# New orders of work on all five engines of a fused graph and attention kernel

### What is the reference?

```python
for _ in range(3):
    a_in = einsum('nm,bmd->bnd', in_mat, h)      # both matrices are adj
    a_out = einsum('nm,bmd->bnd', out_mat, h)
    av = concatenate([a_in, a_out], axis=-1)
    z = sigmoid(lin(av, w3_w, w3_b) + lin(h, u3_w, u3_b))
    r = sigmoid(lin(av, w4_w, w4_b) + lin(h, u3_w, u3_b))
    hv = tanh(lin(av, w5_w, w5_b) + lin(r * h, u5_w, u5_b))
    h = (1.0 - z) * h + z * hv
x = layernorm(x + h)
q, k, v = x @ Wq + bq, x @ Wk + bk, x @ Wv + bv   # split into 8 heads
scores = einsum('bqhd,bkhd->bhqk', q, k) / sqrt(32) + (1.0 - adj) * -1e9
out = einsum('bhqk,bkhd->bqhd', softmax(scores), v)
x = layernorm(x + out @ Wo + bo)
```

### Which lines change?

Each of the five order lists is replaced; the pieces themselves, their waits, sizes and tiles are untouched. Some pieces cross the end of a list, and their lag changes by one with it (`y2:00`, `x1_bo`, several `mask`, `turn` and `score`). Its stated aim is that the orders are planned with an exclusive port lock between VectorE and GpSimd.

```diff
--- before.py
+++ after.py
@@ -39,48 +39,48 @@
 
 
 TENSOR_ORDER = in_order("""
-    turn2:11+2 v:21+1 score:14+2 turn:12+2 turn2:12+2 score:15+2 wl:20+1 w:21+1 turn:13+2 wl:21+1
-    turn2:13+2 score:16+2 u:00 score:17+2 turn:14+2 ul:00 turn2:14+2 t:20+1 t:21+1 turn:15+2 turn2:15+2
-    u:01 turn:16+2 turn2:16+2 mix:13+2 ul:01 turn:17+2 turn2:17+2 a:00 mix:17+2 x1:00+1 spread:10+2 a:01
-    k:00+1 r:00 rl:00 r:01 q:00+1 rl:01 v:00 z:00 z:01 w:00 wl:00 v:01 w:01 wl:01 o:10+2 vv:00+1 ol:10+2
-    t:00 t:01 u:10 u:11 ul:10 score:00+1 score:01+1 a:10 score:02+1 turn:00+1 turn2:00+1 score:03+1 a:11
-    ul:11 score:04+1 turn:01+1 turn2:01+1 r:10 score:05+1 rl:10 turn:02+1 turn2:02+1 r:11 score:06+1
-    rl:11 turn:03+1 z:10 v:10 turn2:03+1 z:11 score:07+1 turn:04+1 turn2:04+1 w:10 x1:10+1 turn:05+1
-    wl:10 turn2:05+1 v:11 w:11 wl:11 q:10+1 turn:06+1 turn2:06+1 vv:10+1 turn:07+1 turn2:07+1 mix:03+1
-    t:10 t:11 k:10+1 mix:07+1 u:20 u:21 a:20 a:21 ul:20 spread:00+1 ul:21 r:20 rl:20 r:21 rl:21 o:00+1
-    v:20 z:20 score:10+1 score:11+1 w:20 ol:00+1 score:12+1 turn:10+1 turn2:10+1 score:13+1 z:21
-    turn:11+1
+    score:16+2 turn2:13+2 u:00 score:17+2 turn:14+2 turn2:14+2 t:20+1 t:21+1 turn:15+2 turn2:15+2 u:01
+    turn:16+2 turn2:16+2 mix:13+2 turn:17+2 turn2:17+2 a:00 spread:10+2 mix:17+2 x1:00+1 a:01 ul:00
+    k:00+1 q:00+1 ul:01 r:00 rl:00 r:01 rl:01 z:00 z:01 v:00 w:00 wl:00 v:01 w:01 wl:01 o:10+2 vv:00+1
+    t:00 t:01 ol:10+2 u:10 ul:10 u:11 ul:11 score:00+1 score:01+1 a:10 score:02+1 turn:00+1 turn2:00+1
+    a:11 score:03+1 score:04+1 turn:01+1 turn2:01+1 r:10 rl:10 r:11 turn:02+1 turn2:02+1 score:05+1
+    rl:11 z:10 score:06+1 turn:03+1 turn2:03+1 z:11 score:07+1 turn:04+1 turn2:04+1 x1:10+1 v:10
+    turn:05+1 turn2:05+1 w:10 wl:10 v:11 q:10+1 w:11 turn:06+1 turn2:06+1 mix:03+1 wl:11 turn:07+1
+    turn2:07+1 vv:10+1 k:10+1 t:10 t:11 u:20 mix:07+1 u:21 a:20 a:21 ul:20 spread:00+1 ul:21 r:20 r:21
+    rl:20 rl:21 v:20 z:20 o:00+1 score:10+1 score:11+1 z:21 score:12+1 turn:10+1 ol:00+1 score:13+1
+    turn2:10+1 v:21 turn:11+1 turn2:11+1 score:14+1 w:20 wl:20 score:15+1 turn:12+1 turn2:12+1 w:21
+    wl:21 turn:13+1
 """)
 SCALAR_ORDER = in_order("""
-    pT:16+2 pT:17+2 a_hi:00 x1T_hi:00+1 sc:10+2 a_hi:01 k_hi:00+1 r_tanh:00 rh_hi:00 oT_hi:10+2
-    q_hi:00+1 r_tanh:01 rh_hi:01 z_tanh:00 z_tanh:01 cand:00 cand:01 hT_hi:00 hT_hi:01 h_hi:00 h_hi:01
-    exp:00+1 exp2:00+1 exp:01+1 a_hi:10 exp2:01+1 pT:00+1 exp:02+1 a_hi:11 exp2:02+1 pT:01+1 exp:03+1
-    exp2:03+1 pT:02+1 r_tanh:10 r_tanh:11 exp:04+1 exp2:04+1 rh_hi:10 z_tanh:10 pT:03+1 exp:05+1
-    rh_hi:11 exp2:05+1 pT:04+1 x1T_hi:10+1 exp:06+1 exp2:06+1 exp:07+1 exp2:07+1 pT:05+1 z_tanh:11
-    cand:10 cand:11 q_hi:10+1 pT:06+1 pT:07+1 hT_hi:10 hT_hi:11 h_hi:10 h_hi:11 k_hi:10+1 a_hi:20
-    a_hi:21 sc:00+1 x_hi:00 oT_hi:00+1 xT_hi:00 x_hi:01 xT_hi:01 r_tanh:20 r_tanh:21 rh_hi:20 rh_hi:21
-    exp:10+1 exp2:10+1 exp:11+1 exp2:11+1 pT:10+1 exp:12+1 z_tanh:20 exp2:12+1 pT:11+1 exp:13+1
-    z_tanh:21 exp2:13+1 pT:12+1 cand:20 exp:14+1 exp2:14+1 cand:21 pT:13+1 exp:15+1 exp2:15+1 pT:14+1
-    exp:16+1 exp2:16+1 pT:15+1 exp:17+1 exp2:17+1
+    pT:16+2 pT:17+2 a_hi:00 x1T_hi:00+1 sc:10+2 a_hi:01 k_hi:00+1 r_tanh:00 q_hi:00+1 r_tanh:01 rh_hi:00
+    z_tanh:00 rh_hi:01 z_tanh:01 oT_hi:10+2 cand:00 cand:01 hT_hi:00 hT_hi:01 h_hi:00 h_hi:01 exp:00+1
+    exp2:00+1 exp:01+1 exp2:01+1 pT:00+1 a_hi:10 a_hi:11 exp:02+1 exp2:02+1 pT:01+1 exp:03+1 exp2:03+1
+    r_tanh:10 pT:02+1 exp:04+1 exp2:04+1 r_tanh:11 rh_hi:10 pT:03+1 rh_hi:11 z_tanh:10 exp:05+1
+    exp2:05+1 pT:04+1 z_tanh:11 x1T_hi:10+1 exp:06+1 pT:05+1 cand:10 exp2:06+1 exp:07+1 exp2:07+1
+    q_hi:10+1 pT:06+1 cand:11 pT:07+1 hT_hi:10 hT_hi:11 k_hi:10+1 h_hi:10 h_hi:11 a_hi:20 a_hi:21
+    x_hi:00 sc:00+1 xT_hi:00 xT_hi:01 oT_hi:00+1 x_hi:01 r_tanh:20 r_tanh:21 rh_hi:20 rh_hi:21 z_tanh:20
+    exp:10+1 exp2:10+1 exp:11+1 exp2:11+1 z_tanh:21 pT:10+1 exp:12+1 exp2:12+1 pT:11+1 exp:13+1
+    exp2:13+1 cand:20 pT:12+1 exp:14+1 exp2:14+1 cand:21 pT:13+1 exp:15+1 exp2:15+1 pT:14+1 exp:16+1
+    exp2:16+1 pT:15+1 exp:17+1 exp2:17+1
 """)
 VECTOR_ORDER = in_order("""
-    mask:17+2 mask2:17+2 y1:20+1 inverse:10+2 norm1:20+1 x1T_lo:00+1 a_lo:00 a_lo:01 norm2:00+2 rh:00
-    oT:10+2 q_lo:00+1 rh:01 oT_lo:10+2 k_lo:00+1 m:00 h_new:00 m:01 h_new:01 hT_lo:00 vb:00+1 hT_lo:01
-    h_lo:00 h_lo:01 mask:00+1 mask2:00+1 mask:01+1 mask2:01+1 mask:02+1 mask2:02+1 mask:03+1 a_lo:10
-    mask2:03+1 a_lo:11 mask:04+1 mask2:04+1 mask:05+1 rh:10 rh:11 mask2:05+1 mask:06+1 mask2:06+1
-    mask:07+1 mask2:07+1 x1T_lo:10+1 y2:10+2 m:10 h_new:10 m:11 norm2:10+2 h_new:11 h_lo:10 h_lo:11
-    q_lo:10+1 vb:10+1 hT_lo:10 k_lo:10+1 hT_lo:11 inverse:00+1 a_lo:20 a_lo:21 oT:00+1 oT_lo:00+1
-    x_lo:00 rh:20 x_lo:01 rh:21 xT_lo:00 xT_lo:01 mask:10+1 mask2:10+1 mask:11+1 mask2:11+1 mask:12+1
-    mask2:12+1 mask:13+1 mask2:13+1 y2:00+1 mask:14+1 mask2:14+1 mask:15+1 mask2:15+1 m:20 h_new:20
-    mask:16+1 m:21 mask2:16+1 h_new:21
+    y2:00+2 mask:14+2 mask2:14+2 mask:15+2 m:20+1 mask2:15+2 h_new:20+1 mask:16+2 m:21+1 mask2:16+2
+    h_new:21+1 mask:17+2 mask2:17+2 y1:20+1 inverse:10+2 norm1:20+1 a_lo:00 x1T_lo:00+1 a_lo:01 rh:00
+    oT:10+2 rh:01 k_lo:00+1 q_lo:00+1 oT_lo:10+2 m:00 h_new:00 m:01 h_new:01 hT_lo:00 hT_lo:01 vb:00+1
+    h_lo:00 h_lo:01 norm2:00+2 mask:00+1 mask2:00+1 mask:01+1 mask2:01+1 mask:02+1 mask2:02+1 a_lo:10
+    a_lo:11 mask:03+1 mask2:03+1 mask:04+1 mask2:04+1 rh:10 mask:05+1 rh:11 mask2:05+1 mask:06+1
+    mask2:06+1 mask:07+1 mask2:07+1 x1T_lo:10+1 y2:10+2 m:10 h_new:10 m:11 h_new:11 inverse:00+1
+    hT_lo:10 hT_lo:11 h_lo:10 h_lo:11 q_lo:10+1 norm2:10+2 k_lo:10+1 a_lo:20 a_lo:21 x_lo:00 oT:00+1
+    xT_lo:00 oT_lo:00+1 x_lo:01 xT_lo:01 rh:20 rh:21 vb:10+1 mask:10+1 mask2:10+1 mask:11+1 mask2:11+1
+    mask:12+1 mask2:12+1 mask:13+1 mask2:13+1
 """)
 POOL_ORDER = in_order("""
-    x1_bo:00+2 rh_lo:20+1 rh_lo:21+1 x1_bo:10+2 kg:20+1 npow2:00+2 keep:20+1 kg:21+1 keep:21+1 npow:20+1
-    rh_lo:00 rh_lo:01 kg:00 keep_x:00 keep:00 kg:01 keep:01 rh_lo:10 rh_lo:11 kg:10 keep:10 kg:11
-    keep:11 npow2:10+2
+    kg:21+1 keep:20+1 npow2:00+2 keep:21+1 npow:20+1 keep_x:00 rh_lo:00 rh_lo:01 kg:00 keep:00 kg:01
+    keep:01 rh_lo:10 rh_lo:11 kg:10 keep:10 npow2:10+2 kg:11 x1_bo:00+1 keep:11 rh_lo:20 rh_lo:21 kg:20
+    x1_bo:10+1
 """)
 DMA_ORDER = in_order("""
-    k_sh:00+1 q_sh:00+1 k_st:00+1 q_st:00+1 xload:00 q_sh:10+1 k_sh:10+1 q_st:10+1 k_st:10+1 store:00+2
+    k_sh:00+1 q_sh:00+1 k_st:00+1 q_st:00+1 xload:00 store:00+2 q_sh:10+1 k_sh:10+1 q_st:10+1 k_st:10+1
     store:10+2
 """)
 
```

### What did one profiled run look like?

One profiled execution on the slowest core, in us unless ns is written; L12 is line 12 of the kernel. 1 busy time (PEld: TensorE's weight loads), 2 busy tenths in 40 slices (PEclk: granted clock), 3 DMA queues, 4 the chain that ended last, 5 costly groups with the idle time before them and its releaser, 6 DMA issues.

```text
span 1450.0 us, 28284 instructions
## 1 busy us (share of the span) xinstructions
PE 1367.3 (94%) x8832; PEld 1146.8 (79%) x8832; DVE 961.0 (66%) x2477; ACT 903.9 (62%) x2191; POOL 429.9 (30%) x390
## 2 busy tenths in 40 slices
PE   5889999999999999999999999999999999999887
PEld 4668787887878788787878878787887878788665
DVE  3455857667685766768576676867667686766743
ACT  3447666576666657666665766666666665666643
POOL 1233223223322332332233234223323322332200
PEclk9999999999999999999999999999999999999975
DMA  4102122211212221121222212222121222212100
GB/s 130 37 21 64 34 73 59 71 45 37 63 47 72 58 64 48 34 63 51 72 58 55 54 35 63 54 72 58 44 61 36 63 57 72 58 42 59 37 8 15
DMA packets 66850, 77.82 MB, mean 54 GB/s; under 512 B 14336, under 2 KB 43776, under 8 KB 66816
## 3 DMA queue, kind: packets, MB, share of 16 engines
q1 hardware_dynamic: 66816, 77.39, 19.9%
HBM read 21.77 MB, written 8.39 MB: 21 GB/s over the span
## 4 chain that ended last, share of the span: by engine, by line
PE 68%; DVE 11%; issue 10%; ACT 9%; DMA 1%; DVEq 0%; SPq 0%; ACTq 0%; POOL 0%; POOLq 0%
PE gate_bank L363 42%; PE turn_bank L516 6%; PE score_bank L363 3%; PE mix_bank L532 3%; PE turn_bank L363 3%; PE score_bank L498 3%; ACT stage L664 3%; PE gate_bank L433 2%; DVE move L770 2%; DVE hT_lo L696 2%; PE mix_bank L363 2%; DVE hT L777 2%; ACT hT_hi L579 1%; PE score_bank L451 1%; DVE stage L855 1%
## 5 line engine op out<-in xcount | busy, mean ns | idle before, releaser
L934 POOL TENSOR_TENSOR rhT_lo<-rhT,rhT_hi 128x512 fp32r<-128x512 f32 x96 | 135.6, 1418 | 737.8 <-ACT rhT_hi L579 737.7
L664 ACT ACTIVATE stage<-stage,neg_max 128x256 f32<-128x256 f32 x512 | 254.6, 500 | 88.2 <-DVE neg_max L855 88.2
L855 DVE CUSTOM_DVE_ANT_0 stage<-score_bank,mask 128x256 f32<-128x256 f32 x512 | 196.8, 419 | 116.0 <-ACT stage L664 77.0
L363 PE MATMUL gate_bank<-aT_hi,w_hi 128*128 128x512 f32 x576 | 236.5, 411 | 8.0 <-ACT aT_hi L579 5.9
L363 PE MATMUL gate_bank<-aT_hi,w_lo 128*128 128x512 f32 x576 | 228.3, 396 | 0.0
L579 ACT ACTIVATE probsT<-turn_bank 128x512 f32<-128x512 f32 x256 | 151.6, 592 | 77.9 <-PE turn_bank L516 77.8
L363 PE MATMUL gate_bank<-aT_lo,w_hi 128*128 128x512 f32 x576 | 181.6, 396 | 0.0
L516 PE MATMUL turn_bank<-ident,stage 128*128 128x128 f32 x1024 | 174.5, 283 | 3.3 <-ACT probsT L579 2.6
L516 PEld LDWEIGHTS turn_bank<-ident,stage 128*128 128x128 f32 x1024 | 126.8, 144 | 33.7 <-issue 6.2
L363 PEld LDWEIGHTS gate_bank<-aT_hi,w_hi 128*128 128x128 f32 x576 | 108.9, 189 | 28.7 <-ACT aT_hi L579 6.6
L770 DVE SCALAR_TENSOR_TENSOR move<-z_tanh,gate_bank 128x512 f32<-128x512 f32 x96 | 65.7, 684 | 92.4 <-ACT gate_bank L629 92.4
(11 more groups left out here) (132 smaller groups left out, 3236.7 us busy)
## 6 DMA issues: line engine op xcount, KB each, us to landing
k_stack<-kT_hi SPq DMA_DIRECT2D x240, 64.0 KB, 2.0
q_stack<-qT_hi SPq DMA_DIRECT2D x240, 64.0 KB, 2.0
xT_in<-xT SPq DMA_DIRECT2D x34, 256.0 KB, 3.3
x_in<-x SPq DMA_DIRECT2D x34, 256.0 KB, 3.6
out<-y SPq DMA_DIRECT2D x32, 256.0 KB, 2.2
k_stack<-kT_lo SPq DMA_DIRECT2D x120, 64.0 KB, 2.0
q_stack<-qT_lo SPq DMA_DIRECT2D x120, 64.0 KB, 2.0
stage<-w4T SPq DMA_DIRECT2D x1, 512.0 KB, 6.8
```

Of the source, the lines that this page charges most:

```text
L363: last = nc.tensor.matmul(psum, left_at(left[l], c), right_at(right[r], c), start=(start and n == 0), stop=(stop and n == wanted[-1]), ski ...
L664: nc.scalar.activation(probs[:, h % 2, n, :], neg_scores[:, h % 2, n, :], ACT.Exp, scale=-1.0, bias=neg_max[b][:, h, n:n + 1], accum_out=s ...
L855: nc.vector.tensor_tensor_reduce(out=neg_scores[:, h % 2, n, :], in0=score_bank[h % 2][:, n * N:(n + 1) * N], in1=mask[:, n, :], scale=1.0 ...
L934: nc.gpsimd.tensor_tensor(rhT_lo[:, c, :], rhT[:, c, :], rhT_hi[:, c, :].bitcast(f32), ALU.subtract).then_inc(rh_lo_made, 1)
```

### What were the times without the change?

| | before |
|---|---|
| median of 3 runs | 1453.29 us (1452.51 to 1456.38) |
| the profiled execution | 1451.78 us, span 1450.0 us |
| TensorE matmuls busy | 1367.3 us, 94% |
| VectorE busy | 961.0 us, 66% |
| ScalarE busy | 903.9 us, 62% |
| GpSimd busy | 429.9 us, 30% |
| mean TensorE clock granted | 0.978 of full speed |

### What happened to the run time?

The kernel now needs 3.0% less time.

The kernel after takes 1408.19 us (median of 4 runs, 1407.06 to 1410.09), the kernel before 1452.9 us on the same chip: a ratio of 0.9696, with a 95% interval of 0.9665 to 0.9726. That is 44.7 us less, against 12 us forecast.

The account below looks back on a forecast made before the run. The prediction took TensorE to bound the loop and subtracted one term for waits won: 1453 - 12 = 1441 us. The range was 1420 to 1462 us in 8 cases of 10.

Parts of the forecast that it names:

- a third of 36.2 us of waits: TensorE's waits on masked heads and the new state: a third counted as won by the new order, -12 us.
- the ceiling of 33 us: TensorE in the loop: idle 2.1 us a pair, 33 us over 16 pairs; no order can go much below that.
- TensorE bounds the loop, at the full clock: The loop: TensorE's matmuls fill 79.03 of 81 us, with the clock at its full level.
- Scores that wait for the masked head (19.9 us) and transposes that wait for the new state: TensorE waits an order can shift: 19.9 us for masked heads, 12.2 us for hT, 4.1 us for move; 36.2 us in all.
- TensorE's regrouping and a shorter ScalarE and VectorE chain win it: More TensorE work behind the first transposes and a shorter chain before hT should show on TensorE; no separate size.
- ScalarE's new list lets the candidate of the second step pass ahead of `probsT`: ScalarE's order, second step: the candidate goes ahead of probsT; no size of its own.
- Part is given back where o's low part no longer covers the first transposes: TensorE's first transposes: o's low part now follows them, so their wait loses cover and part is lost; no separate size.
- the way to a slower kernel: Shorter cover ahead of the transposes: three groups a pair wait 0.6 us each, 29 us instead of 12.2, adding 17, giving 1470.
- Start and drain stay: Before and after the loop: same work, left as they are, with a few us either way in the range.

### Why was the prediction wrong?

The prediction was 1441 us, with 1420 to 1462 as its range; the kernel takes 1408.19 us, 44.7 us less than the one before. The direction and the waits were right. What failed is the size of the gain, a third of 36.2 us of waits, and the ceiling of 33 us behind it; and the cause was not seen.

**The main cause.** The new orders keep VectorE and GpSimd from blocking each other in SBUF where TensorE's work hangs on it. In each pair of batches VectorE split the next input into its low part (`hT_lo<-xT_in`, two instructions) while GpSimd made `rhT_lo` (two instructions); both took turns, VectorE's instructions took 1712 ns in the mean instead of 683, and the masked heads behind them made a score on TensorE wait, which cost 1.49 us a pair. With only these splits moved ahead of the products that start GpSimd, everything else as in the kernel before, the kernel took 1422.2 us against 1453.6. With the order left as it was and GpSimd's work there cut to one column it took 1424.28 us. With the splits put back into the kernel after it took 1463.52 us. Not every meeting is gone: in the kernel after the new state (`hT<-move,kept`) is still lengthened in 19 of 96 cases (47 before), and `oT_lo`, never lengthened before, is in 14 of 32; TensorE waits 1.6 us for `hT` in all.

Point by point:

- *TensorE bounds the loop, at the full clock.* This held: TensorE is busy for 81.83 of 82 us in a turn of the kernel after, clock 1.00.
- *TensorE idles 2.1 us a pair, 33 us in all, and no order can win much more.* This failed. A pair went from 84.96 to 82.10 us, 2.86 less. The span fell by 44.7 us, of which 28.0 were idle time of the matmuls (1450.0 - 1367.3 = 82.7 us before, 1405.3 - 1350.6 = 54.7 after) and 16.7 were counted as busy (1367.3 to 1350.6), with the same 8832 matmuls. A matmul's end is modelled and runs on over the gap behind it, so idle time from busy shares is no ceiling.
- *Scores that wait for the masked head (19.9 us) and transposes that wait for the new state (12.2 us for hT, 4.1 for move) are what an order can shift.* These were the right waits. The first went from 19.9 us to nothing, the second from 12.2 to 1.6, the third stayed (4.3).
- *A third of these 36.2 us is won, 12 us.* This is the term that was mis-sized, and no reason was given for a third. 30.3 us of the 36.2 went (5.9 are left), and a wait was worth more than its idle row: the score's 19.9 us were 1.49 us a pair by the distances of matmul starts, about 22 us over its 15 times.
- *TensorE's regrouping and a shorter ScalarE and VectorE chain win it.* The cause was named wrongly. With TensorE's old order and VectorE's splits moved the kernel has 31.4 of the 44.7 us, with the last normalization of the second batch moved behind the new state as well 36.6. Why VectorE's work ahead of the masked head was late was not asked: the trace of the kernel before had `hT_lo<-xT_in` at 1712 ns beside `hT_lo<-hT` of the same size at 683. The stated aim of the change, orders planned with an exclusive port lock between VectorE and GpSimd, named the cause, and the sum has no term for it.
- *ScalarE's new list lets the candidate of the second step pass ahead of `probsT`.* The lists were misread: `cand:10` passes ahead of three `exp` pieces, `pT:05` stands ahead of it in both lists, and `cand:11` moved behind `pT:06`. No term of the sum stands on it alone.
- *Part is given back where o's low part no longer covers the first transposes.* This did not come: the wait for `hT` fell to 1.6 us in total. Nor did the way to a slower kernel, in which it would have grown to 29 us.
- *Start and drain stay.* This held: 15 distances of 2.86 us are 42.9 of the 44.7 us.

Not settled is the last part. With the two edits of VectorE's list, the splits and the normalization, the kernel takes 1416.97 us, 8.8 more than the kernel after. 0.42 us a pair lies between them (82.52 and 82.10), above all ahead of the third step's transposes. Which of the other changes in the lists wins that was not tried alone.

### What carries over to other kernels?

Compare an instruction's mean time with that of the same shape elsewhere in the same trace before looking at waits: one that takes 1712 ns where its twin takes 683 is meeting something. Give the pieces of VectorE that such a comparison shows lengthened a place where GpSimd is idle or has something short, and look at what stands behind them in the queue, since that sets what a meeting costs: the same four instructions held TensorE up for 1.3 us where the masked heads stood behind them, and for 2.6 us where the piece that makes v did. Take the room that an order can win from the distances of matmul starts and not from idle shares.

### What did the runs show of the hardware?

VectorE and GpSimd take turns instruction by instruction, and only in some pairs of operations. Counted in the trace of the kernel before, overlap being over 50 ns with a GpSimd instruction, long being over 1.2 times the group's shortest:

```
VectorE operation                     operands      shortest  overlapped  long
hT_lo<-xT_in,hT_hi  128x512           SBUF, SBUF      684 ns   32 of 34     32
hT<-move,kept       128x512           SBUF, SBUF      677 ns   49 of 96     47
rhT<-r_tanh,hT      128x512           SBUF, SBUF      684 ns   17 of 64      0
y<-y,mv,rstd        128x256           SBUF            400 ns   16 of 64     16
stats<-y            128x256           SBUF            407 ns   30 of 128     0
move<-z_tanh,gate_bank 128x512        SBUF, PSUM      673 ns   77 of 96      0
stage<-score_bank,mask 128x256        PSUM, SBUF      409 ns  180 of 512     0
```

An operation with one operand in PSUM never got longer by more than 20 ns, however often it met GpSimd. For two operands in SBUF the Trainium skill states the rule in "SBUF — State Buffer", sections "SBUF: two separate sides" and "Who interferes with whom": the second port pair of VectorE is GpSimd's too, it is an exclusive lock held for the whole instruction, and an instruction with two SBUF inputs contends with one of GpSimd that reads SBUF. The traces agree, by 684 ns alone and about 1774 (median) against `rhT_lo`. The section "Who interferes with whom" says that the order of issue decides who is blocked. That fits `rhT<-r_tanh,hT`, which was never lengthened in its 17 meetings: VectorE had begun first each time, and it was GpSimd's `rhT_lo` that took longer, 1607 ns (median) instead of 1292. One case of the kernel after, where VectorE came first by 0.05 us: GpSimd's operation took 1.12 us, its usual time being 0.62, and VectorE's took 0.69.

```profile
709.21 0.69 DVE L777 SCALAR_TENSOR_TENSOR hT<-move,kept 128x512 f32<-128x512 f32 x1
709.26 1.12 POOL L941 TENSOR_SCALAR kept<-z_tanh 128x512 f32<-128x512 f32 x1
```

Operations with a single tensor as input, in SBUF, behave in two ways here, and no run shows why: the normalization `y<-y,mv,rstd` was lengthened in all its 16 meetings, the statistics `stats<-y` by at most 22 ns in 30.

The second thing is TensorE's clock. In the kernel after with the splits put back TensorE stood still for 2.57 us before a score in each of 15 pairs. These are windows around two of these waits, at 760 and at 846 us (window, its length, then busy time of TensorE, its weight loads, VectorE, ScalarE and GpSimd; the figure behind them is the granted clock):

```profile
750.00:760.00 10.00, 9.98 (x58) 8.47 (x57) 7.14 (x11) 7.49 (x13) 2.02 (x2) 1.00 0.40 104
760.00:763.00 3.00, 0.44 (x2) 0.47 (x3) 2.41 (x3) 0.00 (x0) 3.00 (x3) 0.86 0.00 0
763.00:766.00 3.00, 3.00 (x12) 2.51 (x11) 1.46 (x8) 1.97 (x8) 0.54 (x1) 0.57 0.00 0
766.00:772.00 6.00, 6.00 (x40) 5.33 (x39) 4.83 (x21) 4.96 (x15) 3.47 (x4) 1.00 0.00 0
846.00:849.00 3.00, 0.43 (x4) 0.26 (x3) 2.70 (x3) 0.06 (x1) 3.00 (x3) 1.00 0.00 0
849.00:852.00 3.00, 3.00 (x21) 2.74 (x21) 2.05 (x11) 1.98 (x8) 0.83 (x1) 1.00 0.00 0
```

Behind the first wait the clock fell to 0.57 in the mean of three microseconds, near the lower of its two levels, 1.2 GHz, and the matmuls started 0.43 us apart (763.55, 763.98) instead of the 0.23 us of the same kind at 2.4 GHz (767.73, 767.96 in the same trace). So this wait was paid for twice. Behind the second, just as long, the clock stayed at 1.00. In all it fell behind 7 of the 15 waits; what tells them apart is not shown. The waits of 1.33 us in the kernel before, 15 too, showed no fall: the granted clock is 1.00 from 100 to 1370 us there.
